# Fourth quarter of a causal convolution on TensorE instead of VectorE, in the first stage of a Mamba and mixture-of-experts kernel

### What does this kernel compute?

```python
x = jnp.einsum('bld,ed->bel', hidden_states, in_proj_w)          # 512 channels x 512 steps, a batch
xc = jax.lax.conv_general_dilated(x, conv_w, window_strides=(1,), padding=[(d_conv - 1, 0)],
                                  feature_group_count=d_inner, ...)
x = silu(xc + conv_b[None, :, None])
x_dbl = jnp.einsum('bdl,ed->bel', x, x_proj_w)
dt_low, Bm, Cm = jnp.split(x_dbl, [dt_rank, dt_rank + d_state], axis=1)
dt = softplus(einsum('brl,dr->bdl', dt_low, dt_proj_w) + dt_proj_b[None, :, None])
# then: scan over the 512 steps, y = (y + D * x) * silu(z), and the experts
```

### What does the change do?

For quarter 3, ScalarE copies the projection unscaled into `p_acc`. TensorE multiplies it by four diagonal matrices of tap weights and sums into the same bank, the three older taps with shifted columns. Silu reads the bank and adds the bias. ScalarE lays the diagonal matrices once at the start, in `p_wm`, which nothing else used. VectorE has taps for three quarters only; the waits on its counter are renumbered.

```diff
+        tap_w = p_wm[:, 1, :].rearrange("p (k j) -> p k j", k=4)
...
-                wait(pe, conv_done, b * DT + q - 1)
+                if q == 1:
+                    wait(pe, u_ready, b * DT)
+                else:
+                    wait(pe, conv_done, b * (DT - 1) + max(q - 1, 0))
...
+            def taps_by_sums(b):
+
+                q, x = DT - 1, p_acc[:, DT - 1, :]
+                if b == 0:
+                    pe.wait_ge(taps_laid, 1)
+                pe.wait_ge(acc_ready, b * DT + DT)
+                mm(XIN[q % 2][:], tap_w[:, 3, :], x, start=True, stop=False)
+                for back in range(1, 4):
+                    last = mm(XIN[q % 2][:, back:L], tap_w[:, 3 - back, :], x[:, 0:L - back], start=False, stop=back == 3)
+                last.then_inc(taps_summed, 1)
...
-                elif final and q < 3:
-                    pe.wait_ge(conv_done, b * DT + q + 2)
+                elif final and q == 1:
+                    pe.wait_ge(conv_done, B * (DT - 1))
+                elif final and q == 2:
+                    pe.wait_ge(u_ready, B * DT)
...
             pe.wait_ge(consts_made, 7)
+            taps_by_sums(0)
             pe.wait_ge(const_loaded, 16 * 7)
...
                 x_in(b + 1, 3)
                 if b < B - 2:
                     x_in(b + 2, 0)
+                taps_by_sums(b + 1)
...
             def conv_first(b, q):
                 act.wait_ge(xin_ready, b * DT + q + 1)
+                if q == DT - 1:
+                    f(p_acc[:, q, :], XIN[q % 2][:], ACT.Copy).then_inc(acc_ready, 1)
+                    return
...
             def silu_u(b, q):
-                act.wait_ge(conv_done, b * DT + q + 1)
+                if q == DT - 1:
+                    act.wait_ge(taps_summed, b + 1)
+                    f(p_u[:, q, :], XIN[q % 2][:], ACT.Silu, bias=c_convb[:, q:q + 1]).then_inc(u_ready, 1)
+                    return
+                act.wait_ge(conv_done, b * (DT - 1) + q + 1)
...
+            act.wait_ge(consts_made, 5)
+            for k in range(4):
+                last = f(tap_w[:, k, :], ident[:], ACT.Copy, scale=c_conv[:, DT - 1, k:k + 1])
+            last.then_inc(taps_laid, 1)
...
-            for q in range(DT):
+            for q in range(DT - 1):
                 taps(0, q)
...
                 taps(b + 1, 2)
-                taps(b + 1, 3)
```

More of the change, by code:

```diff
@@ L274, in program @@
             gx0_loaded gx1_loaded ex_ready exT_copied eg_ready eu_ready esg_ready eh_ready ehT_ready ehT_copied
-            ey_ready ey_taken scattered tstat_done route_step idx_step waits_passed row_scaled norm_made in_rest moment_done row_joined""".split()
+            ey_ready ey_taken scattered tstat_done route_step idx_step waits_passed row_scaled norm_made in_rest moment_done row_joined taps_laid taps_summed""".split()
         s = {n: sem(n) for n in names}
@@ L304, in program @@
         moment_done, row_joined = s["moment_done"], s["row_joined"]
+        taps_laid, taps_summed = s["taps_laid"], s["taps_summed"]
         row_scaled, norm_made, in_rest = s["row_scaled"], s["norm_made"], s["in_rest"]
@@ L1411, in taps @@
                     if back > 1:
-                        dve.wait_ge(tap_done, (b * DT + q) * 2 + back - 1)
+                        dve.wait_ge(tap_done, (b * (DT - 1) + q) * 2 + back - 1)
                     a = p_acc[:, q, back:L]
```

### What did one profiled run look like?

How to read it: one execution, slowest core, us unless ns; L and a number is a source line. 1 busy time by engine, 2 the same in 40 slices (tenths; PEclk the granted TensorE clock), 3 DMA queues, 4 the chain that set the end, 5 groups by cost and what they waited for, 6 DMA issues and landing times.

```text
span 1007.7 us, 16774 instructions
## 1 busy us (share of the span) xinstructions
PE 884.3 (88%) x4352; PEld 649.7 (64%) x4353; DVE 820.5 (81%) x1348; ACT 530.8 (53%) x1001; POOL 744.8 (74%) x465
## 2 busy tenths in 40 slices
PE   6778556679999899998999999989999999988993
PEld 2323244556666566665666665669999999977992
DVE  5788899999999899989999646678989989898000
ACT  2777834446666566665766332235555554543541
POOL 1536699898999799998997201148888888876873
PEclk9787765599999999999999999999999999999998
DMA  6467832372226622382220420157777787774333
GB/s 201 164 253 294 327 120 95 120 298 92 85 84 240 231 71 83 110 332 97 83 84 32 150 72 21 37 185 207 180 183 220 193 219 196 194 207 93 73 63 42
DMA packets 70499, 151.94 MB, mean 151 GB/s; under 512 B 7841, under 2 KB 25121, under 8 KB 64818
## 3 DMA queue, kind: packets, MB, share of 16 engines
q1 hardware_dynamic: 59922, 126.78, 36.6%
q0 software_dynamic: 10528, 24.65, 12.4%
HBM read 112.61 MB, written 38.80 MB: 150 GB/s over the span
## 4 chain that ended last, share of the span: by engine, by line
PE 55%; DVE 16%; issue 14%; POOL 8%; DMA 4%; ACT 1%; DVEq 1%; SPq 0%; POOLq 0%; ACTq 0%
PE bank L719 9%; PE bank L836 8%; PE bank L838 8%; PE bank L837 8%; PE bank L738 6%; DVE bank L1474 5%; POOL dbu L1280 4%; PE bank L656 4%; DVE gs L1488 4%; PE bank L585 3%; DMA m_u<-u_scratch 2%; PE bank L825 2%; POOL g_p L1296 1%; PE bank L857 1%; PE bank L618 1%
## 5 line engine op out<-in xcount | busy, mean ns | idle before, releaser
L1280 POOL TENSOR_TENSOR dbu<-bcs,m_w 128x2048 f32<-128x2048 f32 x64 | 296.6, 4636 | 19.5 <-DMA u_scratch<-p_u 8.5
L1009 ACT ACTIVATE bank<-m_dt,c_a 128x512 f32<-128x512 f32 x256 | 171.9, 686 | 168.8 <-DVE gs L1488 168.5
L1474 DVE TENSOR_TENSOR_SCAN bank<-bank,dbu 128x512 f32<-128x512 f32 x192 | 229.8, 1215 | 11.8 <-issue 7.6
L719 PE MATMUL bank<-ws_gu,f_xnT 128*128 128x352 f32 x576 | 187.5, 464 | 1.9 <-ACT f_hT L1031 1.6
L656 PE MATMUL bank<-ident,gs 128*128 128x128 f32 x768 | 134.3, 308 | 52.0 <-DVE gs L1488 44.2
L656 PEld LDWEIGHTS bank<-ident,gs 128*128 128x128 f32 x768 | 98.3, 156 | 106.4 <-DVE gs L1488 84.9
L836 PE MATMUL bank<-e_gu_hi,e_xT_hi 128*128 x376 | 129.3, 344 | 6.5 <-DVEq L1655 5.5
L719 PEld LDWEIGHTS bank<-ws_gu,f_xnT 128*128 128x128 f32 x576 | 103.5, 191 | 46.7 <-issue 1.9
L1488 DVE TENSOR_TENSOR gs<-bank,bcs 128x512 f32<-128x512 f32 x192 | 127.0, 668 | 0.0
L838 PE MATMUL bank<-e_gu_hi,e_xT_lo 128*128 x376 | 121.3, 323 | 0.0
L837 PE MATMUL bank<-e_gu_lo,e_xT_hi 128*128 x376 | 121.2, 322 | 0.0
(11 more groups left out here) (183 smaller groups left out, 1682.1 us busy)
## 6 DMA issues: line engine op xcount, KB each, us to landing
bcs<-bc_scratch SPq DMA_DIRECT2D x32, 1024.0 KB, 9.1
e_gu<-in_wgu SPq DMA_DIRECT2D x30, 704.0 KB, 6.3
e_dn<-in_wdn SPq DMA_DIRECT2D x16, 512.0 KB, 4.2
p_x<-in_x SPq DMA_DIRECT2D x4, 1024.0 KB, 6.8
u_scratch<-p_u SPq DMA_DIRECT2D x4, 1024.0 KB, 4.3
silu_z_scratch<-p_sz SPq DMA_DIRECT2D x4, 1024.0 KB, 6.0
dt_scratch<-p_dt SPq DMA_DIRECT2D x4, 1024.0 KB, 4.5
m_dt<-dt_scratch SPq DMA_DIRECT2D x16, 256.0 KB, 3.5
```

The costliest lines, as they stand in the source:

```text
L719: last = mm(dst[:, 0:I], lhs[t], ws_gu[:, t, off:off + I], start=t == 0, stop=t == KH - 1)
L1009: f(HS[k % RING_H][:], m_dt[:, q % 2, :], ACT.Exp, scale=c_a[:, q, n:n + 1]).then_inc(exp_done, 1)
L1280: g.tensor_tensor(part_, Bs[:, gr * GRP:(gr + 1) * GRP, :], w, ALU.mult).then_inc(dbu_ready, 1)
L1474: v.tensor_tensor_scan(to, h, dbu[:, n, :], 0.0, ALU.mult, ALU.add).then_inc(scan_done, 1)
```

### What were the times without the change?

| what | value |
|---|---|
| time, median of 3 runs | 1011.99 us (1010.04 to 1012.99) |
| the profiled execution's own time | 1009.75 us |
| its span | 1007.7 us |
| busy TensorE, VectorE, ScalarE, GpSimd | 884.3, 820.5, 530.8, 744.8 us |
| mean granted TensorE clock | 0.938 |

### What was expected?

The prediction took a once-per-batch loop through TensorE, ScalarE and VectorE to bound the first stage, then GpSimd. Its terms 1.6 + 3.2 + 3.4 - 1.7 = +6.5 us gave 1018.5 us, range 1011.5 to 1022.5.

### What happened to the run time?

Run time went up by 0.91%.

The changed kernel takes 1021.3 us (median of 4 runs, 1018.56 to 1023.91) where the kernel before took 1011.01 us (4 runs, 1009.58 to 1012.99). The ratio is 1.0091 with an interval of 1.0068 to 1.0113, so the change costs 9.2 us (0.0091 x 1011), 6.9 to 11.4; the two medians alone lie 10.3 us apart. The profiled execution of the changed kernel spans 1022.2 us and is the slowest of its four; its mean granted clock is 0.933. That is 14.5 us more than the span before, so single steps are compared within the first stage, and the cost is taken from all runs.

What follows compares the result with a forecast made beforehand.

Steps and rivals of the forecast that it cites:

- a loop through the engines: First stage, once per batch: TensorE input matmuls, turn, x_dbl, ScalarE exponentials, VectorE taps of quarter 2; quarter 3's taps stand outside.
- silu of quarter 3: First stage: it waits for the four new TensorE matmuls, and the three other x_dbl products fill that wait.
- Batch 0: First batch of the first stage: normalisation hides part of the four matmuls' cost, about +1.6 us.
- Batch 1: Second batch of the first stage: four matmuls behind the input matmuls, less 0.3 to 0.7 us of stalls, about +3.2 us.
- Batch 2: Third batch of the first stage: four matmuls behind the input matmuls, less 0.3 to 0.7 us of stalls, about +3.4 us.
- The last batch: No later input matmuls; last silu 1 us sooner, totals 2.3 us: about -1.7 us at full clock, +3 at low.
- a shift passes on to the end: From 113.85 us GpSimd sets the pace, so a shift in the first stage reaches the end of the kernel.
- The strongest way to the other side: First stage: VectorE really sets the loop; 2.3 us saved in four batches, about 1003 us; faster by over 0.3%: 0.08.

### Why was the prediction right, and where its terms were off?

The change costs 9.2 us because TensorE's four float32 matmuls (0.86 us each at full clock, 4.47 us in batch 1 with the clock still low) were put where TensorE's work holds up everything behind it in batches 0, 1 and 2, while the VectorE work that they replace was on the path only at the start and in the last batch, where it is worth about 2 us in all. Three runs show it. With one of the four matmuls and all else of the change, the kernel took 1011.02 us (ratio 0.9997, 0.9979 to 1.0016). With eight it took 1038.41 us (one run). With the four ahead of the next batch's input matmuls instead of behind them, where TensorE would be idle, it took 1014.34 us (ratio 1.0025).

Point by point:

- That the first stage is a loop through the engines in which VectorE's taps of quarter 3 have no part: right for batches 1 and 2. Putting the same work back on VectorE, unused, left the round of batch 1 at 29.55 us (29.70 without), that of batch 2 at 19.80 us (19.81) and the time at 1020.36 us. It was on the path at the start (0.7 us) and in the last batch (1.6 us to the third GpSimd product).
- That silu of quarter 3, which now waits for TensorE, hides behind the other x_dbl products: right. Behind the tap matmuls of batch 1 TensorE was busy 5.30 of 5.30 us.
- Batch 0, forecast +1.6 us: measured +0.9 us, the next input matmuls at 47.24 instead of 46.35 us. Before the change a DMA load of their input, landed at 46.25 us, ended their wait.
- Batch 1, forecast +3.2 us: measured +4.6 us (25.13 to 29.70 us). This is the term that was most mis-sized. The forecast put the four at 3.5 us where the clock has risen, which fits its term here, and at 4.1 us where it has not, which fits its term for batch 2; they took 4.47 us here and 3.43 us there. (The row of 1.88 us for two that it read gives 3.76 us for four, not 3.5; the 3.43 us measured lie nearer to what it wrote.) The first matmul after the input matmuls took 1.71 us instead of 0.86, since the granted clock, 0.50 from 47.2 to 51.0 us, averaged 0.78 over the four, where before it was 1.00 from 49.8 us.
- Batch 2, forecast +3.4 us: measured +3.55 us (16.26 to 19.81 us). The total fits in part by luck. The four took 3.43 us, the input matmuls, turn and first x_dbl products behind them about 0.9 us less than before, as their clock was higher, and the last three `dt_in` matmuls 4.11 us instead of 3.09 us, as their granted clock was 0.66 instead of 0.88. The forecast had no such term.
- The last batch, forecast -1.7 us at full clock: measured -0.7 us from its input matmuls to the third GpSimd product (26.11 to 25.43 us). The clock was at full there behind the input matmuls (granted 1.00 from 104.3 to 113.5 us), the last silu came 0.95 us sooner and the last store could be issued 2.2 us sooner (16.74 to 14.52 us behind these input matmuls), as forecast. With VectorE's work put back, unused, the store was issued 17.0 us behind them again, so it is VectorE's relief that gave this. But the store then took 10.8 us to land instead of 9.3 us, and 1.5 us of the gain went back there; the forecast had no term of its own for the landing.
- Sum by the traces: 0.9 + 4.6 + 3.55 - 0.7 = +8.3 us at the end of the first stage, against 6.5 us forecast and 9.2 us (6.9 to 11.4) in the time. The differences of the terms, measured less forecast, -0.7, +1.4, +0.15 and +1.0 us, cancel in part. That a shift passes on to the end, as forecast, holds roughly: the time moved by 9.2 us for 8.3 us. A single pair of traces does not show it that closely, as the last row of the scan stage is stored 11.3 us later (588.2 to 599.5 us) and the profiled execution is 14.5 us longer.
- The strongest way to the other side, that VectorE with 21.7 us busy of a 26 us batch sets the loop: it did not. Its idle time before the taps of quarter 1 in batch 1 grew from 0.75 to 6.79 us.

What stays open: with the matmuls moved ahead, the third GpSimd product comes at 112.10 us against 113.85 us before, but the last row of the scan stage is stored at the same time (588.2 us in both traces), so the 1.75 us are lost by then, and the time is 0.25% (0.1 to 0.39%) above that of the kernel before. In the traces the rest of the difference is behind that store: to the last scatter of the experts it is 413.8 us against 410.0 us. But the six traces, with the same code in this stretch, have 408.1 to 415.3 us there, so one trace of each does not say whether the first stage is the cause. No run here settles it.

### What carries over to other kernels?

The busiest engine of a stage need not be the one that sets it: look for the wait that ends last, and ask on which side of it the new work comes. Work moved to an engine of the loop costs its full length where that engine is being waited for, and little where it waits itself; here one line of order was worth about 6.7 of 9.2 us. Price the matmuls behind a long idle stretch at the low clock. Work put into the idle stretch can make the matmuls behind it cheaper: here those went from 3.75 to 1.72 us, though the four moved ones rose from 4.47 to 5.38 us in one batch, a gain of 1.1 us there and of 1.6 us in the next batch.

### What did the runs show of the hardware that was not expected?

- Taps by diagonal matrices are no cheaper per tap than on VectorE: 0.86 us for a float32 matmul of 128x512 at full clock and up to 1.71 us at low clock, against 0.77 us (2.31 / 3) for VectorE's multiply and add from the bank. And TensorE needs four where VectorE needs three, as ScalarE's copy makes the last tap: 3.43 us for 2.31 us.
- One store of 1 MB, the last of `u_scratch`, took 9.3 us to land before, 10.8 us in the changed kernel and 7.8 us with the matmuls moved ahead. In the first two the three stores of 1 MB were issued within 0.9 us of each other, in the third the first of them 2.0 us ahead of the second; why the first two differ is not shown. A wait that ended with a DMA did not shift by what was saved ahead of its issue.
- How long the low clock lasts after the restart changed between runs of nearly the same stretch: the first two tap records behind the input matmuls took 1.71 us in the changed kernel, and 0.99 us with eight matmuls, in batch 1.
- The low clock also came while TensorE was busy without a break: in the changed kernel it was busy 4.10 of 4.10 us from 92.6 to 96.7 us, with `dt_in` matmuls of 17 rows, and the granted clock was 0.66 there and 0.50 in the next 3.8 us, all busy too.
